# Graph and feature kernel: setup reordered, node copy moved by one superblock, part of the last sums taken ahead

## Chip, core and metric

One of the eight cores of a Trainium2 chip runs the kernel; its weights, features, edge lists and node table lie in the chip's memory at the start. The metric is the device time of one execution in microseconds (us). The engines are named as in the profile: PE is TensorE, DVE is VectorE, ACT is ScalarE, POOL is GpSimd and SP is SyncE, which only issues transfers; "SPq", "ACTq" and "POOLq" are the instruction queues of those engines.

## What is computed

There are E = 125000 edges, N = 62500 nodes and D = 64 channels. A score is computed for every edge:

```
deg, norm               from the edge list (src, dst)
x = node_emb; out = x/4
3 times:  x = segment_sum(x[src] * norm, dst);  out += x/4
cate_emb = layer_norm(concat(cate_table[5 categories]) @ Wc + bc)
cxn      = batch_norm(cont_features)            (8 features)
cont_emb = layer_norm(cxn @ Wq + bq)
seq      = layer_norm(relu([cate_emb, cont_emb]) @ Wm + bm)
y        = [out[src], out[dst], seq] @ Wf + bf
```

As the last layer is linear, the kernel projects every node on two numbers before the three rounds, and keeps of `seq` only two values per edge: the product with the last weights (`num3`) and the variance (`var3`). The result is `ys + num3 * rstd(var3) + yd`, where `ys` and `yd` are the gathered sums of the source and of the destination.

## The kernel before

**Superblocks.** The edge features are worked off in 125 superblocks (`superblocks()`, L85) of 1000 edges, each in two blocks of 500. A superblock runs 50 steps v = 0 to 49 on every engine. In a step VectorE makes a one-hot matrix of one chunk of the categories (L1596; ScalarE makes the first chunk of each category, L1035 and L1044), and TensorE multiplies it with a slice of the table `T16` (L885). Into the steps the rest is placed by tables of step numbers (`AT_PE`, `AT_ACT`, `AT_DVE`, L142 on): the previous superblock's parts are added (L1544), squared (L987), their variances taken (L859), normalised (L993, L995, L1553), passed through relu (L1000), multiplied with `wm` (L865), given a bias (L1558) and squared and summed (L1007). All order between the engines is by hand-written semaphores; each engine runs its own program in order. VectorE may be 10 one-hot chunks ahead of TensorE (`RING`).

**Superblocks 1 to 11** pack the edge lists as well: VectorE takes the largest keys (`pack_steps`, L1320 and L1323) and makes one-hots of nodes for the degrees (`graph_tile`), which TensorE sums up (L817). In superblocks 1 to 10 TensorE projects nodes too (`project_nodes`, L829) at v = 10, 18, 26, 34 and 42 (`AT_NODES`), into the bank `psO`. VectorE copies the result out (`copy_nodes`, L1561 to L1566) at v = 47 of the same superblock (`AT_NODES_COPY`); before its first projection of the next superblock (v = 10) TensorE waits for that copy (`s_xev`, L825). SP loads the nodes' chunks (L534) behind TensorE's products.

In superblocks 1 to 12 some of the categories come otherwise, per the list `cats` of the plan: three in superblocks 1, 3, 5, 7 and 9, two in 2, 4, 6, 8, 10 and 11, one in 12. For each, GpSimd gathers table rows from memory with eight indirect transfers (`rows_of`, L621, issued by `gather`, L592), and TensorE adds them with eight products (`gathered_rows`, L838) at v = 24, 40 or 46 (`AT_CATS`). The gathers for a category can start once TensorE has used the buffer's last content (`t_rowsfree`).

**Setup.** Ahead of superblock 0 SP loads the table and `Wc`, then the continuous features (4.0 MB, `cont_f`, L477), then the small parameters one after the other (L480), the last of which is `bfb`. ScalarE's queue loads the categories (2.5 MB, `cate_i`, L940), the ends of the edges (L943) and `w4` (L947), sums each feature (L954), later the squares (L958), and takes two roundings of the features (L966). GpSimd casts the categories (L581), then takes the maximum over the partitions (L583). VectorE computes the table (L1157 to L1171), waits for all parameters (L1188), centres two of them, has the feature sums exchanged through TensorE (L1194 to L1199), waits for GpSimd's maximum and scales the table into `T16` (L1202 to L1209). Then it takes the features' first part (L1215), their rest (L1221), the constants of the edge lists (L1231 to L1244), the second rest (L1250), the feature weights (L1255 to L1265), a block of constants for the last layer (L1268 to L1280) and the round counts (L1284 to L1291). SP stores the cast categories (L498), loads those of superblock 0 (L505), stores the table rows (L525) and the three feature parts (L517), each of them when it is ready, and loads the features back (L510). `s_prep` (L1293) releases TensorE, ScalarE and GpSimd, and VectorE's first shift (L1540) begins superblock 0.

**The end.** After superblock 124 its rest is worked off stage by stage (L1106 and L1666): for each stage block 0, then block 1. With the last sums in `var3` ScalarE takes the logarithm and the exponential of all 1000 columns (L1111, L1113), VectorE does three sums over all columns (L1675, L1676, L1680) and SP stores `y` (L563). GpSimd gathers the sources' values in turns until shortly before the end (L746 on).

## Time and profile before

| what | value |
|---|---|
| median of three runs | 3557.42 us (3551.82 to 3573.47) |
| profiled execution | 3554.95 us, of it 3552.8 us span |
| busy, share of the span | PE 94%, DVE 89%, ACT 74%, POOL 77% |
| granted TensorE clock, mean of the span | 0.985 |
| instructions | 67238 |

The busy share counts an engine's own instructions; waits and transfers are not in it. A busy engine is not always the bounding one: the chain that ended last tells which. In the timeline a row's first number is its start in us from the span's begin, the second its duration, and in brackets stands how long the engine was idle before it and what released it.

### The profile page before, as it was taken

What the parts mean: (1) busy time and instruction counts of PE and PEld (TensorE: products, weight loads), DVE (VectorE), ACT (ScalarE), POOL (GpSimd) and SP (SyncE); (2) the same over time, 40 slices, a digit from 0 to 9 for tenths busy, and PEclk for the clock granted to TensorE, in tenths of its full rate; (3) what the DMA queues carried; (4) which work ended last, traced back from release to release, by engine and by line L of the source; (5) the groups of instructions that cost most, each with busy time, mean ns of one, the idle gap of its engine ahead of it and who ended that gap; (6) DMA issues with size and microseconds to landing.
All of it is one profiled execution on the core that took longest, in us unless ns stands there. A gap on an engine that the chain in (4) does not pass through costs nothing.

```text
span 3552.8 us, 67238 instructions
## 1 busy us (share of the span) xinstructions
PE 3330.2 (94%) x16112; PEld 1658.6 (47%) x16112; DVE 3160.5 (89%) x7156; ACT 2622.2 (74%) x5519; POOL 2734.1 (77%) x2034
## 2 busy tenths in 40 slices
PE   1788889998988999999999999999999999999998
PEld 0354444444544544444444444444444444444444
DVE  5978899988777699999999999999999999999997
ACT  3444457776977888787878787878777778787876
POOL 1668878874866778888888888888888888888886
PEclk9989999999999999999999999999999999999999
DMA  7434422222222222222122222122222122222221
GB/s 178 115 95 114 116 62 54 49 61 64 36 46 53 35 73 47 60 48 62 47 62 52 62 46 62 46 61 47 61 47 62 46 61 47 61 47 61 47 61 22
DMA packets 110110, 220.16 MB, mean 62 GB/s; under 512 B 76691, under 2 KB 82784, under 8 KB 93989
## 3 DMA queue, kind: packets, MB, share of 16 engines
q1 hardware_dynamic: 42375, 197.60, 16.9%
q0 software_dynamic: 66832, 17.65, 8.3%
q10 hardware_dynamic: 782, 3.50, 0.5%
q8 instruction: 50, 0.82, 0.1%
q14 instruction: 71, 0.58, 0.1%
HBM read 203.46 MB, written 13.04 MB: 61 GB/s over the span
## 4 chain that ended last, share of the span: by engine, by line
PE 85%; DVE 7%; issue 3%; ACT 2%; DMA 2%; POOL 1%; DVEq 0%; SPq 0%; ACTq 0%; POOLq 0%
PE bank L885 67%; PE bank L865 6%; PE bank L859 6%; PE bank L814 3%; PE bank L850 2%; DVE wide L1596 2%; PE bank L829 1%; POOL gath L592 1%; DMA wide<-in_cate 1%; DVE top L1320 1%; ACT oh_lo L1024 1%; PE bank L817 1%; DVE X L1544 1%; DVE keys L1323 1%; DVE oh_lo L1345 0%
## 5 line engine op out<-in xcount | busy, mean ns | idle before, releaser
L885 PE MATMUL bank<-wide,T 125*128 125x500 f16 x11780 | 2697.3, 376 | 67.7 <-DVE wide L1596 55.7
L1596 DVE TENSOR_SCALAR wide<-wide 125x1000 f16<-125x1000 f16 x5316 | 2310.4, 477 | 214.8 <-PE bank L885 201.9
L885 PEld LDWEIGHTS bank<-wide,T 125*128 125x128 f16 x11780 | 1122.9, 99 | 1467.1 <-issue 158.2
L592 POOL DMA_INDIRECT gs<-out_d,slot_src x946 | 1320.5, 1396 | 283.0 <-issue 273.5
L1044 ACT ACTIVATE wide<-dist,one 125x1000 f16<-125x1000 f16 x574 | 644.9, 1124 | 69.3 <-PE bank L885 42.9
L1035 ACT ACTIVATE dist<-wide 125x1000 f16<-125x1000 f16 x574 | 588.6, 1025 | 10.5 <-DVE wide L1540 7.6
L592 POOL DMA_INDIRECT wide<-T_d,slot_cate x240 | 323.6, 1349 | 117.4 <-issue 93.7
L981 ACT ACTIVATE wide<-bank,sc_i 64x500 f32<-64x500 f32 x250 | 165.8, 670 | 312.7 <-PE bank L885 312.7
L1000 ACT ACTIVATE wide<-wide,b,g 128x500 f32<-128x500 f32 x250 | 200.6, 802 | 168.9 <-DVE wide L1553 167.3
L592 POOL DMA_INDIRECT sqj<-dis_d,listmem x160 | 244.0, 1525 | 65.2 <-issue 59.1
L865 PEld LDWEIGHTS bank<-wm,wide 128*125 128x125 f32 x2000 | 261.1, 192 | 36.8 <-ACT wide L1000 2.9
L859 PE MATMUL bank<-SQ,blockones 128*128 128x500 f32 x500 | 257.4, 596 | 14.4 <-ACT wide L993 11.9
L699 POOL DMA_INDIRECT yd_d<-gdst,listmem x160 | 222.3, 1389 | 48.8 <-issue 48.8
L592 POOL DMA_INDIRECT gdst<-out_d,listmem x160 | 222.3, 1390 | 48.7 <-issue 48.7
L865 PE MATMUL bank<-wm,wide 128*125 128x65 f32 x2000 | 252.4, 270 | 3.0 <-ACT wide L1000 2.1
L592 POOL DMA_INDIRECT gath<-u_d,listmem x144 | 202.8, 1408 | 61.8 <-issue 43.0
L993 ACT ACTIVATE wide<-bank,eps 128x500 f32<-128x500 f32 x250 | 166.9, 667 | 101.4 <-PE bank L859 100.9
L1007 ACT ACTIVATE ZQ<-ZB 125x64 f32<-125x64 f32 x1000 | 239.0, 240 | 0.0
L987 ACT ACTIVATE SQ<-X 128x500 f32<-128x500 f32 x250 | 152.6, 612 | 100.7 <-DVE X L1544 100.7
L1544 DVE SCALAR_TENSOR_TENSOR X<-bank,sc_i,wide 64x500 f32<-64x500 f32 x250 | 181.6, 727 | 43.9 <-ACT wide L981 32.2
L1540 DVE TENSOR_SCALAR wide<-wide,pidx 125x5000 f16<-125x5000 f16 x125 | 192.1, 1537 | 1.2 <-issue 1.1
L1553 DVE TENSOR_TENSOR wide<-X,wide 128x500 f32<-128x500 f32 x250 | 166.8, 667 | 27.7 <-ACT wide L995 26.9
(232 smaller groups left out, 2222.1 us busy)
## 6 DMA issues: line engine op xcount, KB each, us to landing
wide<-cate_d SPq DMA_DIRECT2D x125, 1220.7 KB
nodemem<-in_node SPq DMA_DIRECT2D x50, 312.5 KB, 3.2
gs<-out_d,slot_src POOLq DMA_INDIRECT x946
wide<-cxp_d SPq DMA_DIRECT2D x750, 15.6 KB
cxp_d<-wide SPq DMA_DIRECT2D x6, 875.0 KB
wide<-T_d,slot_cate POOLq DMA_INDIRECT x240, 4.0
wide<-in_cont SPq DMA_DIRECT2D x1, 3500.0 KB
u_d<-nodemem POOLq DMA_DIRECT2D x3, 875.0 KB, 4.5
```

What stands on the lines that cost most here:

```text
L592: G.indirect_dma_start(out=out, out_offset=None, in_=table, in_offset=bass.IndirectOffsetOnAxis(index, 0)).then_inc(done, 16)
L699: G.indirect_dma_start(out=yd_d, out_offset=bass.IndirectOffsetOnAxis(packed[:, 2, t:t + 1], 0), in_=gdst[:, t:t + 1], in_offset=None, bou ...
L859: mm(psCV[:, 0:BLK], lhsT=blockones[:, :], rhs=SQ[b][:, :], start=True, stop=True).then_inc(t_V, 1)
L865: last = mm(psZ[0:P, t * (D + 1):(t + 1) * (D + 1)], lhsT=R[b][:, t * P:(t + 1) * P], rhs=wm[:, :], start=True, stop=True, skip_group_chec ...
L885: ins = mm(psA[q][b][:, 0:BLK], lhsT=T16[:, j, c, :], rhs=onehot[kt % RING][:, b * BLK:(b + 1) * BLK], start=kt == 0, stop=kt == count - 1 ...
L1000: A(R[b], SD[b], ACT.Relu, scale=g12[:, :], bias=b12[:, :]).then_inc(t_R, 1)
L1007: last = A(ZQ[b][:, t, :], ZB[b][:, t, 0:D], ACT.Square, accum_out=var3[:, ds(i * TILES + (b * TB + t), 1)])
L1035: A(dist[k % 2][:, :], cate_b[q][:, c, :], ACT.Abs).then_inc(t_dist, 1)
L1044: A(onehot[0], dist[k % 2][:, :], ACT.Relu, scale=-1.0, bias=one[:, :]).then_inc(t_ohf, 1 + len(cats) if last else 1)
L1540: V.tensor_scalar(cate_b[q], cate_b[q], pidx[:, 0:1], None, ALU.subtract).then_inc(t_cm, 1)
L1544: V.scalar_tensor_tensor(X[q][b][0:D, :], psA[q][b][0:D, 0:BLK], sc_i[0:D, 0:1].bitcast(f32), lo_part[b], ALU.mult, ALU.add).then_inc(t_x, 1)
L1596: made = V.tensor_scalar(onehot[kt % RING], cate_b[q][:, c, :], float(P * jj), None, ALU.is_equal)
```

## The change

1. Setup: ScalarE loads `w4` first, waits until the features are in, and only then issues the loads of the categories and the ends. GpSimd takes the table's maximum before it casts the categories. VectorE scales the table before it waits for the parameters, and does the block of constants for the last layer right behind the centring, ahead of the exchange of the feature sums.
2. The node copy of superblock r+1 is done by VectorE at v = 4 of superblock r+2 instead of at v = 47 of its own. There are ten copies before and after.
3. End: `MOST` = 992 columns, all but those of the last superblock, get their logarithm behind `lo_copy` and their exponential behind the squares of the last superblock; VectorE does two of their sums between the normalising and the bias, and the third behind the bias. The eight other columns follow at the end. The constant `k0` is added to `yd` behind `add_parts`.

```diff
+MOST = E // P - SB // P
-AT_NODES_COPY = 47
+AT_NODES_COPY = 4
@@ gpsimd
+            pool.wait_ge(s_tmax, 1)
+            G.partition_all_reduce(tmax[:, 1:2], tmax[:, 0:1], 128, RMAX).then_inc(s_tall, 1)
             pool.wait_ge(s_cate, 32)
             G.tensor_copy(cate_h, cate_i).then_inc(s_cateh, 1)
-            pool.wait_ge(s_tmax, 1)
-            G.partition_all_reduce(tmax[:, 1:2], tmax[:, 0:1], 128, RMAX).then_inc(s_tall, 1)
@@ scalar
-            act.wait_ge(s_tabT, 16)
+            act.wait_ge(s_w4, 1)
...
+            act.wait_ge(s_cont, 32)
             for a, b in HEADS:
                 act.dma_start(cate_i[a:b, :], cate[a:b, :]).then_inc(s_cate, 16)
...
-            act.wait_ge(s_w4, 1)
...
-            act.wait_ge(s_cont, 32)
             for f in range(CONT):
@@ scalar, the end
+            for b in range(NB):
+                lo_copy(i, q, b)
+            act.wait_ge(t_zq, (NSB - 1) * NB + PRIME)
+            A(var3[:, 0:MOST], var3[:, 0:MOST], ACT.Ln, scale=1.0 / D, bias=eps[0:P, :]).then_inc(s_fs, 1)
+            for b in range(NB):
+                square(i, q, b)
+            act.wait_ge(s_fs, 1)
+            A(var3[:, 0:MOST], var3[:, 0:MOST], ACT.Exp, scale=-0.5).then_inc(s_fs, 1)
...
@@ vector, setup
...
             dve.wait_ge(s_par, 16 * NPAR)
             centre(bqr[:, :], 1, D)
             centre(wq6[:, :], XROWS, D)
             dve.sem_inc(s_bqp, 1)
+            centre(wm[:, 0:D], 128, D)
...
             dve.wait_ge(s_sqs, CONT)
@@ vector, body
-                    if project is not None and v == AT_NODES_COPY:
-                        copy_nodes(project, graph[1])
+                    if graph and graph[0] == 0 and graph[1] and v == AT_NODES_COPY:
+                        copy_nodes(graph[1] - 1, graph[1] - 1)
@@ vector, the end
+            for b in range(NB):
+                add_parts(i, q, b)
             dve.wait_ge(s_ydl, 16)
             link(V.tensor_scalar(yd, yd, k0[:, 1:2], None, ALU.add))
+            for b in range(NB):
+                normalise(i, q, b)
+            def sums(a, b, done):
+                dve.wait_ge(s_fs, done)
+                link(V.tensor_tensor(num3[:, a:b], num3[:, a:b], var3[:, a:b], ALU.mult))
+                return V.tensor_tensor(num3[:, a:b], num3[:, a:b], yd[:, a:b], ALU.add)
+            link(sums(0, MOST, 2))
+            for b in range(NB):
+                last_bias(i, b)
...
-            V.tensor_tensor(ys, ys, num3[:, :], ALU.add).then_inc(s_y, 1)
+            V.tensor_tensor(ys[:, 0:MOST], ys[:, 0:MOST], num3[:, 0:MOST], ALU.add)
+            link(sums(MOST, COLS, 4))
+            V.tensor_tensor(ys[:, MOST:COLS], ys[:, MOST:COLS], num3[:, MOST:COLS], ALU.add).then_inc(s_y, 1)
```

## Rows read from the trace of the kernel before

**Rows 1.** The page's part 4: the chain that ended last, its share of the span by engine.
```profile
PE 85%; DVE 7%; issue 3%; ACT 2%; DMA 2%; POOL 1%; DVEq 0%; SPq 0%; ACTq 0%; POOLq 0%
```

**Rows 2.** The timeline of the setup, 0 to 104: start, duration, engine, line, operation, idle before and releaser.
```profile
19.08 3.49 DVE L1171 TENSOR_REDUCE tmax<-listmem 125x1 f32<-125x3200 f32 x1
...
40.64 1.04 ACT L954 ACTIVATE sqj<-wide 125x1000 f32<-125x1000 f32 x1 [27.66 <-DMA wide<-in_cont]
40.97 4.35 POOL L581 CAST wide<-wide 125x5000 f16<-125x5000 int32 x1 [36.35 <-DMA wide<-in_cate]
...
47.06 0.21 DVE L1145 TENSOR_REDUCE wsum<-bqr 1x1 f32<-1x64 f32 x1 [23.16 <-DMA bfb<-in_bf]
...
50.95 1.13 ACT L958 ACTIVATE sqj<-wide,bstat 125x1000 f32<-125x1000 f32 x1 [1.06 <-DVEq L1199]
51.14 0.28 SPq L505 DMA_DIRECT2D wide<-cate_d  x1
51.18 0.38 POOL L583 PARTITION_ALL_REDUCE tmax<-tmax  x1 [5.86 <-issue]
...
60.53 7.17 SPq L525 DMA_DIRECT2D T_d<-T  x6
60.60 2.69 DVE L1215 TENSOR_SCALAR wide<-wide,bstat 125x1000 bf16<-125x1000 f32 x4
...
78.48 6.96 ACT L966 ACTIVATE wide<-wide 125x4000 bf16<-125x4000 f32 x2
...
85.75 8.79 DVE L1250 TENSOR_TENSOR wide<-wide 125x4000 f32<-125x4000 f32 x2
...
97.26 0.22 DVE L1145 TENSOR_REDUCE wsum<-wm 128x1 f32<-128x64 f32 x1
...
100.75 0.16 DVE L1280 TENSOR_TENSOR k<-k,bfb 125x1 f32<-125x1 f32 x1
...
103.22 1.52 DVE L1540 TENSOR_SCALAR wide<-wide,pidx 125x5000 f16<-125x5000 f16 x1 [1.10 <-issue]
```

**Rows 3.** The copy's line L1566: what its engine sat idle for, us and times.
```profile
  PE bank L829: 26.9, 10
```

**Rows 4.** The timeline of GpSimd from 255 to 430: gathers of table rows.
```profile
255.98 1.20 POOL L592 DMA_INDIRECT wide<-T_d,slot_cate  x1 [10.49 <-PE bank L838]
...
293.89 1.29 POOL L592 DMA_INDIRECT nodemem<-T_d,slot_cate  x1 [0.31 <-issue]
...
426.81 1.19 POOL L592 DMA_INDIRECT nodemem<-T_d,slot_cate  x1 [0.30 <-issue]
```

**Rows 5.** The timeline of the end.
```profile
3543.33 1.13 ACT L1111 ACTIVATE var<-var,eps 125x1000 f32<-125x1000 f32 x1
...
3545.63 1.20 DVE L1675 TENSOR_TENSOR num<-num,var 125x1000 f32<-125x1000 f32 x1 [1.49 <-ACT var L1113]
...
3549.32 0.77 SPq L563 DMA_DIRECT2D out_y<-keys  x2
```

**Rows 6.** DMA traffic from 6 to 24.
```profile
DMA packets 175, 4.62 MB, mean 256 GB/s; under 512 B 0, under 2 KB 0, under 8 KB 0
```

**Rows 7.** Windows of 76:80 and 196:232: length, busy of each engine, granted clock, DMA share, GB/s.
```profile
76.00:80.00 4.00, 0.32 (x2) 0.24 (x2) 3.31 (x6) 3.01 (x3) 0.00 (x0) 1.00 0.05 20
...
196.00:232.00 36.00, 30.17 (x153) 18.79 (x152) 26.13 (x74) 14.26 (x36) 28.98 (x24) 0.81 0.42 105
```

**Rows 8.** The timeline of VectorE around the first node copy.
```profile
160.08 0.26 DVE L1566 COPY xnode<-bank 125x100 f32<-125x100 f32 x1 [2.97 <-PE bank L829]
...
164.43 1.10 DVE L1596 TENSOR_SCALAR wide<-wide 125x1000 f16<-125x1000 f16 x2
```

**Rows 9.** Groups of TensorE from 133 to 500: busy, mean ns, idle before and releasers.
```profile
L885 PE MATMUL bank<-wide,T 125*128 125x500 f16 x572 | 169.6, 397 | 38.7 <-DVE wide L1596 37.9 <-ACT wide L1044 0.3
```

**Rows 10.** The timeline of TensorE: gathered rows of superblocks 5 and 9, the last category.
```profile
299.52 0.60 PE L838 MATMUL bank<-ident,nodemem 125*128 125x125 f16 x8
...
429.58 0.61 PE L838 MATMUL bank<-ident,nodemem 125*128 125x125 f16 x8
```

More of the change, by code:

```diff
@@ L936, in _ @@
             A = nc.scalar.activation
-            act.wait_ge(s_tabT, 16)
-            for a, b in HEADS:
-                act.dma_start(cate_i[a:b, :], cate[a:b, :]).then_inc(s_cate, 16)
-            for k, x in enumerate((src_e, dst_e)):
-                for a, b in HEADS:
-                    act.dma_start(ends[a:b, k, :], x[a:b, :]).then_inc(s_ends, 16)
             act.wait_ge(s_w4, 1)
@@ L950, in _ @@
             act.wait_ge(s_cont, 32)
+            for a, b in HEADS:
+                act.dma_start(cate_i[a:b, :], cate[a:b, :]).then_inc(s_cate, 16)
+            for k, x in enumerate((src_e, dst_e)):
+                for a, b in HEADS:
+                    act.dma_start(ends[a:b, k, :], x[a:b, :]).then_inc(s_ends, 16)
             for f in range(CONT):
@@ L1105, in _ @@
             i, q = NSB - 1, (NSB - 1) % 2
-            for step in (lambda b: lo_copy(i, q, b), lambda b: square(i, q, b), lambda b: rstd(i, b), lambda b: relu(i, b),
-                         lambda b: last_square(i, b)):
+            for b in range(NB):
[6 more added lines that the diff above has]
+            A(var3[:, 0:MOST], var3[:, 0:MOST], ACT.Exp, scale=-0.5).then_inc(s_fs, 1)
+            for step in (lambda b: rstd(i, b), lambda b: relu(i, b), lambda b: last_square(i, b)):
                 for b in range(NB):
                     step(b)
-            act.wait_ge(s_fin, 1)
-            A(var3[:, :], var3[:, :], ACT.Ln, scale=1.0 / D, bias=eps[0:P, :]).then_inc(s_fs, 1)
-            act.wait_ge(s_fs, 1)
-            A(var3[:, :], var3[:, :], ACT.Exp, scale=-0.5).then_inc(s_fs, 1)
+            act.wait_ge(t_zq, NSB * NB + PRIME)
+            A(var3[:, MOST:COLS], var3[:, MOST:COLS], ACT.Ln, scale=1.0 / D, bias=eps[0:P, :]).then_inc(s_fs, 1)
+            act.wait_ge(s_fs, 3)
+            A(var3[:, MOST:COLS], var3[:, MOST:COLS], ACT.Exp, scale=-0.5).then_inc(s_fs, 1)
         @block.vector
@@ L1209, in _ @@
             dve.sem_inc(s_t16, 1)
+            dve.wait_ge(s_par, 16 * NPAR)
+            centre(bqr[:, :], 1, D)
+            centre(wq6[:, :], XROWS, D)
+            dve.sem_inc(s_bqp, 1)
+            centre(wm[:, 0:D], 128, D)
+            link(V.tensor_tensor(gw[:, :], v3[:, 0, :], v3[:, 2, :], ALU.mult))
+            link(V.tensor_tensor(wtmp[:, :], wm[:, 0:D], gw[:, :], ALU.mult))
+            link(V.tensor_reduce(wm[:, D:D + 1], wtmp[:, :], AX.X, ALU.add))
+            link(V.tensor_copy(brow[:, 0:D], v3[0:P, 3, :]))
+            centre(brow[:, 0:D], P, D)
+            link(V.tensor_tensor(wtmp[0:P, :], brow[:, 0:D], gw[0:P, :], ALU.mult))
+            link(V.tensor_reduce(brow[:, D:D + 1], wtmp[0:P, :], AX.X, ALU.add))
+            link(V.tensor_tensor(wtmp[0:P, :], v3[0:P, 1, :], v3[0:P, 2, :], ALU.mult))
+            link(V.tensor_reduce(k0[:, 0:1], wtmp[0:P, :], AX.X, ALU.add))
+            link(V.tensor_tensor(k0[:, 1:2], k0[:, 0:1], bfb[:, :], ALU.add))
+            dve.wait_ge(s_sqs, CONT)
+            dve.sem_inc(s_bs, 1)
+            dve.wait_ge(s_bt, 1)
+            V.tensor_scalar(bstat[:, 0, :], psS[0:P, 0:CONT], 1.0 / E, None, ALU.mult)
+            link(V.tensor_scalar(bstat[:, 2, :], psS[0:P, 0:CONT], -1.0 / E, None, ALU.mult))
+            dve.sem_inc(s_bmean, 1)
             dve.wait_ge(s_cateh, 1)
@@ L1665, in _ @@
             i, q = NSB - 1, (NSB - 1) % 2
-            for step in (lambda b: add_parts(i, q, b), lambda b: normalise(i, q, b),
-                         lambda b: last_bias(i, b)):
-                for b in range(NB):
-                    step(b)
-            dve.wait_ge(t_zq, NSB * NB + PRIME)
-            dve.sem_inc(s_fin, 1)
+            for b in range(NB):
+                add_parts(i, q, b)
             dve.wait_ge(s_ydl, 16)
             link(V.tensor_scalar(yd, yd, k0[:, 1:2], None, ALU.add))
-            dve.wait_ge(s_fs, 2)
-            link(V.tensor_tensor(num3[:, :], num3[:, :], var3[:, :], ALU.mult))
-            link(V.tensor_tensor(num3[:, :], num3[:, :], yd, ALU.add))
+            for b in range(NB):
[7 more added lines that the diff above has]
+                last_bias(i, b)
             for h in range(2):
```

23 lines of the change are left out of this document (1 added, 22 removed).

## The prediction

> **What bounds the kernel now.** I read the chain that ended last first [rows 1]: TensorE holds 85% of it, so what is won before the superblocks or in their VectorE waits is kept only if TensorE really starts or resumes earlier. Then the timeline of the setup [rows 2]. TensorE's superblocks begin with VectorE's 103.22 row; up to there VectorE sets the pace. It is idle for 23.16 us until 47.06, behind the last parameter, which is queued on SP after the features; only then come the sums' exchange, the table's scaling (up to 60.60) and the feature splitting. Third, the ten superblocks 1 to 10 that pack the edge lists: VectorE stood idle 26.9 us in ten waits in front of the node copy [rows 3]. Fourth, the gathers of GpSimd in these superblocks [rows 4]; fifth the end [rows 5].
>
> **1. Setup.** The forecast starts from VectorE's maximum at 19.08+3.49 = 22.6 [rows 2].
> - GpSimd's all-reduce now comes before its cast. Its 5.86 us of idle before it [rows 2] is not explained by a wait, so I count it after 22.6: the maximum is out at 22.6+5.9+0.4 = 28.9. It could be hidden in the wait (0) or be paid again at each return from a cast (twice 5.86); the first would give the maximum at 23.0, the second would put the cast 5.86 later.
> - Scaling takes what it takes now, from the all-reduce's end at 51.6 to the store's issue at 60.53, 8.9 us [rows 2], and 0.3 for the release: done at 38.1. Then the centring behind the parameters (six small instructions from 47.06, 1.4) and the moved block (97.26 to 100.91, 3.7, fourteen instructions): 43.2.
> - Features: 125 x 8000 x 4 bytes = 4.0 MB. Between 6 and 24 us both queues together moved 4.62 MB in 18 us, 256 GB/s [rows 6]. With the features alone on the engines they are in at 6.1+15.6+about 2 = 24, instead of 40.6. ScalarE then issues six loads (3 us, as it does now at the start) and has its table load of 1.3 behind these, no longer in the wait. Eight sums from 28.3 at 1.16 each end at 37.6, so VectorE at 43.2 does not wait for them. The means are out after the exchange with TensorE, 1.0: 44.2, where ScalarE's squares began at 50.95.
> - Categories: 2.5 MB need 9.8 us after the issue at 25, plus the parameters' share of the engines. Bounds: in at 35, or as late as the end of the present load stage, 44. I take 39, cast (4.35) done at 43.4. So it is hidden, by 0.8, behind VectorE; if not, up to 4.
> - The splitting (L1215) starts at 44.2 instead of 60.60: 16.4 earlier. Its successors keep their pace (ScalarE's squares, 10.0 from 44.3, stay ahead of L1221), and the 3.7 moved block is gone from behind L1250. So VectorE's chain could give 20.1.
> - What comes late next is SP. It waits for the cast, stores the categories (from the cast's end at 45.32 to the next load's issue at 51.14, 5.8), loads them back, then issues the table stores (7.17) and the first feature stores. Table stores could begin at 49.6 instead of 60.53, but behind a 1.25 MB broadcast load just issued (5 us). The feature stores have to land before ScalarE overwrites the part (L966); the engines were through with them by 76, 16 us after 60.53 [rows 2, 7]. New: 49.6+5+16 = 70.6 at the most for both halves, 67 for the first, where ScalarE would want it at 78.48-16.2 = 62.3. Part 1 then is ready at 70.6, and VectorE, through its keys at 69.5, waits 1.1 for it. L966 and L1250 take 3.5 and 4.3 per half, so the third and fourth L966 are out at 83, before VectorE's last constants at 84. Setup ends at 84.1: **19 us earlier** than 103.22, between 13 and 22 by the bounds above.
>
> The trace shows 5.86 before the first all-reduce. The Trainium skill, GPSIMD Engine Reference, section Instruction dispatch, says the first call to a freshly loaded library pays about 6 us with no visible instruction; the row agrees, and it says nothing of a second payment.
>
> The moved block on VectorE now runs (39.5 to 43.2) beside GpSimd's cast (39 to 43.4); in the trace they never overlap [rows 2], so its price is 0 to 4.35. I take 0 to 1. The Trainium skill, SBUF — State Buffer, section Who interferes with whom, says a VectorE instruction with two SBUF inputs and a GpSimd instruction that reads SBUF exclude one another for the whole instruction. By it the block waits out the cast and the setup gains 15, not 19.
>
> **2. The node copy.** It leaves v=47 and comes at v=4 of the next superblock. There TensorE's last node product (v=42) must be through. VectorE needs some 4.4 us from v=48 to v=4 (from the copy's end at 160.3 to the one-hots at 164.43 and beyond), and its wait was 2.7 on the mean (26.9/10), 2.97 the first time [rows 3, 8], so it doesn't wait there. The copy itself (0.26) stays. TensorE reads the result's freedom at v=10 only, so nothing is behind it. VectorE then holds TensorE up: in front of the one-hot products TensorE idled 37.9 us for VectorE from 133 to 500 [rows 9], 3.4 per superblock, and ScalarE's squares, which wait for VectorE's sums, would come earlier too. So nearly all of 2.7 per superblock can be turned into time, 25 in all, if nothing else takes over.
>
> Something does. GpSimd issues 24 and 16 row gathers in turn. From 255.98 to 428.0 it issued 104 of them and waited for nothing: 172.0/104 = 1.65 us each, 66.2 per pair of superblocks [rows 4]. TensorE's two pairs from 299.52 to 429.58 took 65.0 each [rows 10]. The rows for superblock 5 were issued at 295.2, 4.3 before use; those for superblock 9 at 428.0, 1.6 before. GpSimd is at its limit already. It can gain only where it waited: the 10.49 at 255.98 shrinks by what TensorE has won until then, three waits of 2.7, of which I take 95%: 7.7. Then superblock 9's last gathered product comes 7.7 earlier and not more. The two copies behind it count in full again, as GpSimd has 16 gathers there in a 33 us superblock: 2 x 2.7 x 0.95 = 5.1. **Sum 13 us**; at half effect 7; 25 if gathers did not bind.
>
> SP's node loads wait for TensorE's products, not for the copy, and shift with them.
>
> **3. The end.** Now 43.33 to 49.32: two activations of 1000 columns (the first 1.13), three sums of 1.20, then the store [rows 5]; 6.0. New: two activations and three sums of 8 columns, about 0.2 each with their releases: 1.3. Saved 4.7. Against it: Ln of 992 columns goes ahead of the first square (1.1), Exp ahead of the first rstd (estimated together at 1.4), and VectorE does its two sums (2.4) before the bias, of which I take half to be in its idle time: the bias comes 2.6 later. The add of the gathered sources lies beside ScalarE's last squares. **2 us**, bounds 0 and 4.
>
> **Sum.** 19+13+2 = 34 from 3554.95 (span 3552.8): 3521. The runs' median, 3557.42, is 2.5 above the profiled execution, and they spread from 3551.8 to 3573.5, so the answer in runs is 3521 to 3524; I give 3522.
>
> **The rivals.**
> - A. Gathers don't bind (they start earlier, or go faster than 1.65): the copy gives 25, the sum is 46, **3510** in runs. For it: TensorE's gaps behind the copy, 3.4, are larger than the 2.7. Against: 104 gathers without one wait. 0.17.
> - B. The load of the all-reduce's code is paid again at the cast, or the cast and the moved block exclude each other, or the categories land at 44: setup 13, copy at half, 7, end 1: 21, **3536**. Against: the margins above are small but on three different resources. 0.27.
> - C. Slower: TensorE, ahead of the gathers, stands idle before v=24 and v=46 and its granted clock falls. Already 196 to 232 was granted 0.81 [rows 7], and there TensorE was busy 30.17 us. A superblock at 0.5 for half of its 30 us would cost 7.5; over ten, 75, less 34 won: 41 slower, **3598**. It decides from 3.4 us per superblock on. Against: superblock idle time falls, and the lower clock followed VectorE-bound gaps. 0.05.
> - D. The copy change does nothing, since VectorE meets its next wait at the bias 2.7 later: 19+2 = 21, 3536 too. Against: TensorE's 37.9 us of waiting for one-hots [rows 9] lies right behind the copies. 0.06.
>
> **How the numbers follow.** My forecast keeps 0.45. Range 3506 to 3545: it takes in A and reaches past B and D. A measurement can tell about 1%, 36 us: 3522 is only just short of it. A and under half of the forecast (0.26 of its 0.45) give faster 0.43; the rest of it, B and D, 0.52; slower, C and a little of others, 0.05.
>
> **What would show it.** VectorE's first shift (L1540) at 84, splitting at 44, L966's first at 67; no idle before the copy; GpSimd's wait in superblock 4 near 2 to 5 us instead of 10.49 and, new, TensorE waiting for gathered rows from superblock 7 on; the last store 4 us after the last square. Wrong would be a splitting that waits for the cast, or a TensorE that never waits for rows.

## The result, and the profile after

| | before | after |
|---|---|---|
| median of seven runs, us | 3557.42 (3549.54 to 3573.47) | 3524.05 (3522.00 to 3539.88) |
| span of the profiled execution, us | 3552.8 | 3521.1 |
| granted TensorE clock, mean | 0.985 | 0.981 |

The ratio is 0.9905, with a 95% interval of 0.9888 to 0.9922: 33 us faster, where the forecast was 3522 and the range 3506 to 3545. The medians differ by 33.4 and the two spans by 31.7; the ledger below is that of the spans.

| part | forecast | measured | read from |
|---|---|---|---|
| setup | 19 | 13.8 | VectorE's first shift at 89.41, before at 103.22 [rows 2] |
| superblocks 1 to 12, node copy | 13 | 16.8 | TensorE's last gathered product of superblock 12, 424.0 after the first shift before, 407.1 after |
| last low copy to the store of `y` | 2 | 1.1 | 18.65 before, 17.51 after |
| sum | 34 | 31.7 | |

What lies between superblock 12 and the last low copy was not changed: 3003.5 before and 3003.6 after. In the experiments it came to as much as 3009.4. So an effect of under some 6 us is read from its own part of the trace; in the time of a whole run it drowns.

**Setup.** The timeline of the changed kernel from 22 to 90, in the order of time (columns as in [rows 2]; line numbers are those of the changed kernel):

```profile
22.84 0.62 POOL L582 PARTITION_ALL_REDUCE tmax<-tmax  x1 [18.23 <-DVE tmax L1177]
...
27.59 1.05 ACTq L946 DMA_DIRECT2D wide<-in_cate  x2
...
28.53 3.49 DVE L1200 TENSOR_TENSOR T<-listmem,T 125x3200 f16<-125x3200 f32 x1
...
31.88 1.04 ACT L953 ACTIVATE sqj<-wide 125x1000 f32<-125x1000 f32 x1
...
37.19 0.16 DVE L1222 TENSOR_TENSOR k<-k,bfb 125x1 f32<-125x1 f32 x1
...
40.84 4.35 POOL L584 CAST wide<-wide 125x5000 f16<-125x5000 int32 x1 [17.38 <-DMA wide<-in_cate]
...
45.15 2.88 POOL L586 DMA_DIRECT2D slot_cate<-in_cate_tiles  x2
45.23 3.95 DVE L1236 TENSOR_SCALAR wide<-wide,bstat 125x1000 bf16<-125x1000 f32 x4 [3.14 <-POOL wide L584]
...
49.33 2.69 DVE L1236 TENSOR_SCALAR wide<-wide,bstat 125x1000 bf16<-125x1000 f32 x4
...
51.81 13.08 SPq L526 DMA_DIRECT2D T_d<-T  x6
...
64.94 23.91 SPq L518 DMA_DIRECT2D cxp_d<-wide  x12
...
72.01 6.96 ACT L965 ACTIVATE wide<-wide 125x4000 bf16<-125x4000 f32 x2 [7.65 <-DMA cxp_d<-wide]
```

The all-reduce follows VectorE's maximum at once. The parameters, the scaled table and the moved block are done at 37.3. The categories land at 40.8, and the split waits for their cast. The table stores then keep SP busy for 13.08 us, so the first feature stores land late and ScalarE stands before L965 for 7.65 us. VectorE pays for it in its longest waits of 40 to 90 (us in total, times, longest):

```profile
DVE bstat L1228 <- PE bank L788: 4.5, 1, 4.5
DVE wide L1271 <- ACT wide L965: 4.1, 1, 4.1
DVE wide L1236 <- POOL wide L584: 3.1, 1, 3.1
```

The first of the three cost nothing: it ended at 41.85, and the cast ended later.

**The node copy.** Its group in the changed kernel, to be held against [rows 3]; behind the second bar its engine's idle time, then the count:

```profile
L1572 DVE COPY xnode<-bank 125x100 f32<-125x100 f32 x10 | 2.4, 245 | 4.1 <-PE bank L830 4.1
```

The waits fell from 26.9 us to 4.1. Where they turned into time, and where not, is seen between the last gathered products of superblocks 1, 5, 9 and 12:

| stretch | before | after | gain |
|---|---|---|---|
| first shift to superblock 1 | 57.74 | 57.10 | 0.64 |
| 1 to 5 | 138.56 | 129.12 | 9.44 |
| 5 to 9 | 130.06 | 129.96 | 0.10 |
| 9 to 12 | 97.59 | 90.94 | 6.65 |

So four superblocks in the middle gave nothing although their copy waits were gone. The windows of those stretches in the changed kernel (length, busy of PE, PEld, DVE, ACT, POOL, granted clock, DMA share, GB/s):

```profile
146.51:213.82 67.31, 60.47 (x317) 37.85 (x316) 57.82 (x161) 30.43 (x70) 52.11 (x41) 0.85 0.44 108
213.82:275.63 61.81, 56.52 (x318) 35.75 (x317) 54.57 (x153) 30.43 (x70) 49.61 (x38) 0.89 0.47 117
275.63:341.13 65.50, 52.14 (x318) 32.97 (x316) 59.87 (x166) 30.44 (x70) 52.99 (x42) 0.95 0.50 126
341.13:405.59 64.46, 61.16 (x317) 38.60 (x317) 52.88 (x148) 30.43 (x70) 52.56 (x40) 0.81 0.39 98
```

Before, the two pairs behind [rows 10] were 64.8 and 65.3 long with TensorE busy 53.2 and 53.4 of them, both at a clock of 0.97. Now in the one TensorE is busy 52.1 and waits 6.7 for gathered rows; in the other it is busy 61.2 with the same 317 products, at a clock of 0.81. The two look different in the trace and are of nearly the same length; which limit each stands at is asked below.

**The end.** VectorE in the changed kernel:

```profile
3509.87 1.18 DVE L1682 TENSOR_TENSOR num<-num,var 125x992 f32<-125x992 f32 x1
3511.09 1.19 DVE L1683 TENSOR_TENSOR num<-num,keys 125x992 f32<-125x992 f32 x1
3512.31 0.43 DVE L1564 TENSOR_TENSOR ZB<-bank,brow 125x260 f32<-125x260 f32 x1
3514.84 0.43 DVE L1564 TENSOR_TENSOR ZB<-bank,brow 125x260 f32<-125x260 f32 x1 [2.10 <-PE bank L866]
```

Both early sums lie right ahead of block 0's bias (L1564, 3512.31). They delay it by little: the product for which it waits anyhow ended at 3511.92. TensorE's rows of the end, before and after (L859 and L860 are the variances, L865 and L866 the products with `wm`):

```profile
3532.81 1.11 PE L859 MATMUL bank<-SQ,blockones 128*128 128x500 f32 x2 [1.97 <-ACT SQ L987]
...
3537.97 1.09 PE L865 MATMUL bank<-wm,wide 128*125 128x65 f32 x8 [2.11 <-ACT wide L1000]
```

```profile
3502.97 2.04 PE L860 MATMUL bank<-SQ,blockones 128*128 128x500 f32 x2 [2.64 <-ACT SQ L986]
3505.86 2.01 PE L860 MATMUL bank<-SQ,blockones 128*128 128x500 f32 x2 [0.86 <-ACT wide L992]
3509.98 1.94 PE L866 MATMUL bank<-wm,wide 128*125 128x65 f32 x8 [2.11 <-ACT wide L999]
```

Counted from the last low copy, the bias of block 0 comes at 12.16 instead of 8.42, 3.74 later. Of that 0.68 is the logarithm ahead of the squares and 0.36 the sums. The other 2.7 is TensorE's clock: two pairs of variances (2.04 and 2.01 for 1.11 and 1.08) and the product (1.94 for 1.09) ran at 0.50, where the kernel before had 1.00. From the last logarithm to the store it is 1.2 instead of 6.0, 4.8 less.

### The profile page after: what moved, and what is told of

Read it like the earlier page. It is cut to its first block, busy times and chain, and to the rows that moved or that the text cites. A ratio compares the mean times of both kernels' runs of the same rounds, so it can differ in the third digit from the quotient of the medians.

```text
span 3521.1 us, 67241 instructions
## 1 busy us (share of the span) xinstructions
PE 3337.5 (95%) x16112; PEld 1670.3 (47%) x16112; DVE 3158.7 (90%) x7159; ACT 2622.9 (74%) x5521; POOL 2730.0 (78%) x2034
## 4 chain that ended last, share of the span: by engine, by line
PE 84%; DVE 6%; POOL 4%; issue 2%; DMA 2%; ACT 2%; SPq 0%; DVEq 0%; ACTq 0%
PE bank L886 67%; PE bank L860 6%; PE bank L866 5%; PE bank L815 3%; PE bank L851 2%; POOL wide L593 2%; DVE wide L1602 1%; POOL gath L593 1%; ACT oh_lo L1023 1%; POOL nodemem L593 1%; DMA wide<-in_cont 1%; PE bank L830 1%; DVE X L1550 0%; DVE oh_hi L1376 0%; PE bank L818 0%
## 5 line engine op out<-in xcount | busy, mean ns | idle before, releaser
L1043 ACT ACTIVATE wide<-dist,one 125x1000 f16<-125x1000 f16 x574 | 644.9, 1124 | 70.6 <-PE bank L886 43.5
L593 POOL DMA_INDIRECT sqj<-dis_d,listmem x160 | 246.0, 1537 | 65.3 <-issue 58.9
L866 PEld LDWEIGHTS bank<-wm,wide 128*125 128x125 f32 x2000 | 264.3, 194 | 38.6 <-ACT wide L999 3.6
L860 PE MATMUL bank<-SQ,blockones 128*128 128x500 f32 x500 | 257.4, 596 | 13.8 <-ACT wide L992 10.1
L866 PE MATMUL bank<-wm,wide 128*125 128x65 f32 x2000 | 255.6, 272 | 3.4 <-ACT wide L999 2.1
L1546 DVE TENSOR_SCALAR wide<-wide,pidx 125x5000 f16<-125x5000 f16 x125 | 193.2, 1546 | 1.2 <-issue 1.1
```

The lines of the kernel that those rows point to most:

```text
L593: G.indirect_dma_start(out=out, out_offset=None, in_=table, in_offset=bass.IndirectOffsetOnAxis(index, 0)).then_inc(done, 16)
L860: mm(psCV[:, 0:BLK], lhsT=blockones[:, :], rhs=SQ[b][:, :], start=True, stop=True).then_inc(t_V, 1)
L866: last = mm(psZ[0:P, t * (D + 1):(t + 1) * (D + 1)], lhsT=R[b][:, t * P:(t + 1) * P], rhs=wm[:, :], start=True, stop=True, skip_group_chec ...
L1043: A(onehot[0], dist[k % 2][:, :], ACT.Relu, scale=-1.0, bias=one[:, :]).then_inc(t_ohf, 1 + len(cats) if last else 1)
L1546: V.tensor_scalar(cate_b[q], cate_b[q], pidx[:, 0:1], None, ALU.subtract).then_inc(t_cm, 1)
```

## The experiments

All ratios are against the kernel before, run on the same chip. "First shift" is VectorE's first L1540 of the kernel before (L1546 in the changed one), "to 12" the time from there to superblock 12's last gathered product (424.0 before, 407.1 after), "tail" the time from the last low copy's start to the store of `y` (18.65 before, 17.51 after).

### The three parts by themselves

The first kernel has only the setup's hunks of the change, the second only the copy's, the third only the end's.

> The kernel before with the setup's reordering alone. My theory: the setup is a term of its own, 13.8 us (VectorE's first shift at 89.4 instead of 103.2), and the rest of the kernel only moves along: 13 to 15 faster, with the copy's wait in front of the node copies still at 27 us in ten. Rival: part of the gain behind 89.4 comes from the setup too, because GpSimd starts its gathers against another phase of TensorE; then more than 18. Second rival: gathers eat some of it, less than 10.

> The kernel before with the node copy one superblock later alone. Theory: the wait of 26.9 us in ten disappears, TensorE's last gathered product of superblock 7 waits for GpSimd's gathers by 4 to 8, and the whole kernel gains 15 to 18. Rival (VectorE meets its next wait instead): under 5. Rival (the gathers never bind): 25.

> The kernel before with the 992 columns ahead alone. Theory: from the last superblock's first low copy to the store 17.5 instead of 18.65, 1.1 faster, not to be told from no change in the runs. Rival: the later bias and the longer idle time of TensorE cost as much as the shorter sums win, 0 or slightly slower.

| | ratio (95%) | span | first shift | to 12 | tail |
|---|---|---|---|---|---|
| setup alone | 0.9954 (0.9931 to 0.9977) | 3549.9 | 90.8 | 432.1 | |
| copy alone | 0.9948 (0.9930 to 0.9967) | 3538.2 | 103.0 | 407.7 | |
| end alone | 0.9988 (0.9968 to 1.0007) | 3564.7 | | 432.8 | 17.3 |

Within their intervals the parts add up: 16.4, 18.5 and 4.3 us of 3557, together 39, against 33 for all three, and the intervals of the parts reach 6 us or more to either side. The end alone is not to be told from no change. The copy acts on its own as in the whole change (407.7 for 407.1). Where the old copy stays, "to 12" is anywhere from 424 to 433 between profiled executions with all gathers, and the kernel before, at 424.0, is the lowest of them; with the new place and all gathers it is 407 to 408 in four kernels, and 404, 410 and 414 in the others. So the 16.8 of the ledger is what one pair of executions shows, and others would have shown 17 to 26. By stretches it is steadier. From superblock 1 to 5 the three kernels with the old copy and all gathers took 136.7 to 138.6 and the seven with the new one 125.2 to 131.1; from 9 to 12 they took 97.6 to 98.0 and 88.8 to 91.7. From 5 to 9 the old copy took 130.1 twice and 138.6 once, with the setup alone, at a clock of 0.90, and the new one 129.6 to 130.2, or 134.9 with the relu behind. The setup's hunks leave the copy's waits at 31.6 in ten.

In the copy-only kernel the stretch from 5 to 9 is again 130.1 long, and TensorE waits for no rows at all in it, where I had expected a wait of 4 to 8: it is busy 119.4 instead of 106.5, and its waits for one-hots fell from 14.5 to 2.2. What VectorE gave, 12.3, TensorE took itself, 12.8 more busy time. Here is a place where the clock fell, in the copy-only kernel; a stall of 2.4 us ends at 334.84:

```profile
334.84 0.59 PE L850 MATMUL bank<-wide,wqx 48*64 48x500 bf16 x1 [2.40 <-issue]
```

The windows around it, columns as above:

```profile
317.00:333.00 16.00, 14.55 (x82) 8.12 (x80) 15.49 (x43) 5.92 (x9) 12.95 (x11) 1.00 0.55 143
333.00:353.00 20.00, 18.16 (x68) 12.31 (x69) 13.73 (x40) 9.81 (x28) 16.34 (x13) 0.50 0.34 84
353.00:357.00 4.00, 4.00 (x37) 2.94 (x36) 2.58 (x8) 0.00 (x0) 3.08 (x4) 0.93 0.25 56
```

With the stall the granted clock falls from 1.00 (2.4 GHz) to 0.50 (1.2 GHz), stays there for 20 us in which TensorE is busy for 18.2, and comes back. The kernel before has that stall in the same superblock and falls too, but for about 4 us:

```profile
350.00:354.00 4.00, 3.68 (x20) 2.92 (x21) 2.98 (x11) 3.23 (x5) 3.39 (x3) 0.63 0.16 36
```

The stall's cause is in ScalarE's order. Its relu (L1000) stands at step 15 and waits for VectorE's normalising; behind it in its queue stands the reading of the variances at step 17, and for that the feature product of step 21 waits. The profile names no releaser for that wait ("issue"); that this order is its cause is shown by the edit of the relu further down, with which the wait is gone.

```profile
332.45 0.80 ACT L1000 ACTIVATE wide<-wide,b,g 128x500 f32<-128x500 f32 x1 [4.02 <-DVE wide L1553]
333.16 1.02 ACT L1035 ACTIVATE dist<-wide 125x1000 f16<-125x1000 f16 x1
334.09 0.66 ACT L993 ACTIVATE wide<-bank,eps 128x500 f32<-128x500 f32 x1
```

### Do the gathers bind?

```diff
# half the gathers (the category sums take the neighbouring tile's rows)
-                    for t in range(TILES):
+                    for t in range(0, TILES, 2):
                         gather(rowsT[g][:, t, :], T16_d[g], ...
# relu behind (another kernel)
-AT_ACT = dict(lo=(0, 1), ..., rstd=(12, 17), relu=(15, 20), ...
+AT_ACT = dict(lo=(0, 1), ..., rstd=(12, 17), relu=(18, 20), ...
```

Half the gathers in the changed kernel:

> The changed kernel with every second gather of table rows left out (TensorE uses the even tiles' rows twice, so its products and their number stay, and the scores of the odd tiles are not the reference's). GpSimd then needs 33 us for a pair of superblocks instead of 65. Theory G (GpSimd's gathers set the pace of superblocks 5 to 9, as I forecast): a pair falls from 65 to 60 or less, and the kernel is 8 to 12 faster than the changed one. Theory C (what the copy set free in superblocks 5 to 9 was eaten by TensorE's clock: idle for one-hots fell from 14.5 to 2.2, but its busy time in 130 us rose from 106.6 to 119.4 and the granted clock fell from 0.97 to 0.83): the pairs stay at 63 to 65, only the 6.7 of waiting for gathered rows in superblock 7 goes, and the kernel is 0 to 5 faster.

Relu behind, in the changed kernel with all its gathers:

> The changed kernel with ScalarE's relu of block 0 one place behind the rstd of block 1 (step 18 instead of 15), so that the rstd, for which TensorE's feature product waits, no longer stands behind a relu that waits for VectorE. Theory C: the stalls of 2.4 in front of the feature product in superblocks 3, 5, 7 and 9, behind which the granted clock falls to half, go, and the edge list superblocks become 5 to 15 shorter. Theory G: the stalls go, but GpSimd keeps the pace at 65 per pair; under 3. Either way the relu later by 0.7 in the ordinary superblocks could cost up to 0.1 each, 10 in all, if it reaches TensorE's product.

Half the gathers in the kernel before, and both edits together in the changed kernel:

> The kernel before, in which GpSimd gathers only every second tile of rows in superblocks 1 to 12 (the product uses the neighbour's rows, so the categories' sum is not the reference's). Theory: before the change the gathers were just not binding (1.6 to 4.3 us of slack), the node copy was; so halving them gives at most 4 us: first shift at 103, third-category products of superblock 12 at 420 to 424 after it (424.0), ratio 0.999 to 1.000, and the node copy still waits 27 us in ten. Rival: the 14 us that the same edit gave the changed kernel do not come from the bound of GpSimd's issue but from what its gathers take of the shared engines and memory; then the kernel before gains about 14 us as well, ratio 0.996.

> The changed kernel with every second tile of rows gathered (the sum is not the reference's) and relu at steps 18 and 20 instead of 15 and 20. Relu later alone freed TensorE (busy 102 of 130 us) but gained nothing because the gathers kept the pace. Theory: with the gathers out of the way the freed TensorE counts: superblock 12's product at 380 to 387 after the first shift (392 with half gathers alone, 407 changed), 5 to 12 us of span below 3507.9. Rival: VectorE's one-hot matrices are next in line, and 392 stays within 2.

| kernel | ratio (95%) | span | to 12 | 5 to 9 | PE busy in it | clock in it |
|---|---|---|---|---|---|---|
| before | 1 | 3552.8 | 424.0 | 130.1 | 106.5 | 0.97 |
| before, half gathers | 0.9992 (0.9975 to 1.0008) | 3568.9 | 435.3 | 136.1 | 119.0 | 0.87 |
| changed | 0.9905 (0.9888 to 0.9922) | 3521.1 | 407.1 | 130.0 | 113.3 | 0.88 |
| changed, relu behind | 0.9905 (0.9882 to 0.9927) | 3522.8 | 404.1 | 134.9 | 107.2 | 0.90 |
| changed, half gathers | 0.9860 (0.9830 to 0.9890) | 3507.9 | 392.2 | 119.4 | 110.9 | 0.90 |
| changed, both | 0.9804 (0.9775 to 0.9834) | 3487.6 | 374.3 | 114.0 | 106.6 | 0.94 |

Read from below. With both edits the changed kernel is 36 us faster by the medians and 33.5 by the spans, of which 32.8 lie in "to 12". I had expected 5 to 12 us from the relu on top of half gathers and it gave 20. Each alone gives less than its share: half gathers 14, more than either theory had, and the relu nothing. With the relu alone TensorE's two longest waits of the stretch 5 to 9 tell why; they end in front of superblock 7's and superblock 9's last gathered products:

```profile
340.54 1.02 PE L839 MATMUL bank<-ident,nodemem 125*128 125x125 f16 x8 [8.33 <-DMA nodemem<-T_d,slot_cate]
...
405.15 1.02 PE L839 MATMUL bank<-ident,nodemem 125*128 125x125 f16 x8 [7.92 <-DMA nodemem<-T_d,slot_cate]
```

The 5.6 us of stalls before the feature product are gone and TensorE needs 107.2 busy us (the 102 of 130 in the expectation of both edits is a window with 604 of the 633 products). But it waits 20.9 for gathered rows, 16.2 in these two and 4.7 in three shorter ones. So GpSimd's pace caps that stretch, as forecast. With half gathers alone no wait for rows is left, and the clock decides: its two pairs took 63.9 us at 0.84 and 55.5 at 0.97. At 0.84 that is only 0.9 less than the 64.8 which pairs with all gathers take at the same clock. So the changed kernel has **two limits at nearly one height**: GpSimd's gathers, 64.6 us for the pair 7 to 9 in which TensorE with the relu behind waited 7.9 for them, and TensorE with its spells at half clock, up to 63.9. With both out of the way:

```profile
260.76:374.79 114.03, 106.60 (x634) 67.17 (x633) 105.98 (x307) 61.46 (x140) 53.50 (x41) 0.94 0.43 116
```

In the kernel before, half the gathers gave nothing in runs. Its VectorE waited more in front of the node copy, 43.5 us for 26.9, and the time stayed:

```profile
L1566 DVE COPY xnode<-bank 125x100 f32<-125x100 f32 x10 | 2.6, 262 | 43.5 <-PE bank L829 43.5
```

That its profiled execution is 16 us longer than that of the kernel before is not the edit's doing: its twelve runs spread from 3542.9 to 3571.1, and the profiled one was the slowest.

It does not follow that GpSimd had time to spare in the kernel before. The eight gathers of superblock 9's last category took 2.7 to 4.3 us to land, and TensorE's weight load waited for them, so both stood at the same point:

```profile
429.58 0.44 PEld L838 LDWEIGHTS bank<-ident,nodemem 125*128 125x128 f16 x8 [0.60 <-DMA nodemem<-T_d,slot_cate]
```

With half of them the pair from 5 to 7 took 62.5 us instead of 64.8, with the same 53.2 of busy time at the same clock of 0.97; the next pair took 73.6 instead of 65.3, at 0.79 for 0.97. So the gathers were about level with the rest there as well, and the clock hid the little that they gave back. This is read from one execution of each. The relu was not moved in the kernel before, and what that is worth there is open.

### The setup's stores, and the end

```diff
# table first: SP stores the table before it waits for the cast
+            sp.wait_ge(s_t16, 1)
+            for k, c in enumerate(CATS):
+                for a, b in HEADS:
+                    sp.dma_start(T16_d[k]..., T16[a:b, :, c, :]).then_inc(s_t16st, 16)
             sp.wait_ge(s_cateh, 1)
...
# end ahead: the 992 columns' logarithm, exponential and two sums
# before the last superblock's low copies and parts
-            for b in range(NB):
-                lo_copy(i, q, b)
             act.wait_ge(t_zq, (NSB - 1) * NB + PRIME)
             A(var3[:, 0:MOST], ... ACT.Ln ...)
-            for b in range(NB):
-                square(i, q, b)
             A(var3[:, 0:MOST], ... ACT.Exp, scale=-0.5)
-            for step in (lambda b: rstd(i, b), ...
+            for step in (lambda b: lo_copy(i, q, b), lambda b: square(i, q, b), lambda b: rstd(i, b), ...
```

> The changed kernel with SP's six stores of the table ahead of its wait for the cast categories, so that the broadcast load of the categories and the feature stores follow without them. Theory: the changed kernel's setup lost 5 to 6 of the forecast 19 because the table stores stood behind the broadcast load and took 13.1 to issue instead of 7.2, and ScalarE waited 7.65 and VectorE 4.05 for the first feature part to be stored: here both waits fall under 1.5, the first shift comes at 83 to 85 and the kernel is 4 to 6 faster than the changed one, 36 to 38 faster than before. Rival: the transfers themselves are the limit (same bytes in the same time), then the wait only moves to the category load or to the later parts and the gain is under 2.

> The changed kernel with Ln, Exp and the first two sums of the 992 columns ahead of the last superblock's low copies and parts, into the 4.7 and 3.8 us in which ScalarE and VectorE stand idle there. Theory: the change kept 2.4 of its 4.7 us out of its own reach by putting them into the last chain; from the low copy's start to the store 17.5 becomes 13.5 to 14.5 in the trace, 3 to 4 less. Rival: the logarithm's wait for the previous superblock's last squares, or VectorE's sums, delay the last low copy, and under 1 is won.

The third kernel has both and, besides, GpSimd's load of the tiles' categories (`slot_c`) ahead of its cast:

> Candidate: the changed kernel with the table stores ahead of the cast's wait, GpSimd's load of the categories' tiles ahead of its cast, and the 992 columns ahead of the last chain. The load of tiles beside VectorE's splitting made its first half 3.95 instead of 2.69; moved, that is 2.7 again. Theory: first shift at 83.5 to 84.5, the store 3 to 4 earlier behind it: 8 to 10 faster than the changed kernel, about 3514 to 3516. Rival: the earlier load of tiles delays the features (24 us) and all behind: then first shift no earlier than 85.1.

| | ratio (95%) | span | first shift | tail |
|---|---|---|---|---|
| table first | 0.9903 (0.9881 to 0.9925) | 3517.6 | 85.06 | |
| end ahead | 0.9917 (0.9893 to 0.9941) | 3523.7 | | 13.8 |
| both and the tiles' load first | 0.9894 (0.9870 to 0.9917) | 3521.5 | 89.0 | 13.8 |

Table first in its own trace:

```profile
32.13 12.66 SPq L500 DMA_DIRECT2D T_d<-T  x6
...
66.40 6.96 ACT L965 ACTIVATE wide<-wide 125x4000 bf16<-125x4000 f32 x2 [2.40 <-DMA cxp_d<-wide]
```

The table stores lie in SP's idle time, ScalarE's wait shrinks from 7.65 to 2.40, VectorE's wait in front of L1271 vanishes, and the first shift comes at 85.06. That is the cause of the largest part of the setup's missing time, shown. It is 4.3 us in the setup's own part (85.1 to 86.3 in three kernels with this order of the stores, 88.9 to 90.8 in six with the other) and nothing in runs, where 4 to 6 had been expected. One reason: this kernel's superblock 7 doesn't wait for rows, as that of the changed kernel does for 6.7 us, but its clock there is 0.84 for 0.95, and the pair from 5 to 7 takes 65.4 for 65.5. A wait was traded for the clock, once more.

With the tiles' load first the categories come late, the rival to that edit: the cast starts at 45.63 and the first shift at 89.0, the gain of the table stores gone again. In runs it is not faster than the changed kernel, where 8 to 10 us had been expected.

```profile
23.32 3.85 POOL L584 DMA_DIRECT2D slot_cate<-in_cate_tiles  x2
45.63 4.35 POOL L586 CAST wide<-wide 125x5000 f16<-125x5000 int32 x1 [18.46 <-DMA wide<-in_cate]
...
50.02 2.69 DVE L1232 TENSOR_SCALAR wide<-wide,bstat 125x1000 bf16<-125x1000 f32 x4 [8.09 <-POOL wide L586]
```

The last row is the splitting's first half, with that load no longer beside it: 2.69 us, where it took 3.95 beside the load.

### A better version

Table first and end ahead, without the tiles' load; and the same with two gathered categories in superblock 7 instead of three:

```diff
-        plan += [(1, [dict(cats=(0, 1) if r % 2 else (0, 1, 2), graph=(0, r), project=r)])]
+        plan += [(1, [dict(cats=(0, 1) if r % 2 or r == 6 else (0, 1, 2), graph=(0, r), project=r)])]
```

> The changed kernel with two edits: the table stores are issued ahead of the wait for the cast categories, and in the end logarithm, exponential and two sums over the 992 columns are put ahead of the last superblock's low copies and parts (not the slot load, which cost the setup its gain before). Theory that both add up: first shift at 85.1 (89.4 in the changed kernel), last low copy's start to store 13.9 us (17.5), so 8 us of span fewer than the changed kernel: 3513, in runs ratio about 0.988 against the kernel before. Rival: the rest of the 112 superblocks in between differs by up to 5 us from one profiled execution to the next and TensorE's clock gives part back, so the ratio is 0.990 again as in the changed kernel, although first shift and end are as said.

> The first kernel of this batch, in which superblock 7 has two gathered categories instead of three: 96 gathers for 104 from superblock 4's to 9's. Theory of the gathers' pace: 8 x 1.65 = 13 us of GpSimd are won, against five more one-hot chunks on VectorE (about 2.8 us) and ten products more for eight fewer on TensorE: superblock 12's product at 398 to 402 after the first shift (407), span 5 to 9 below the first kernel's, ratio about 0.986. Rival: VectorE and TensorE pay the whole of it back in superblock 7 and 8, and it is within 2 us of the first kernel.

| | median | ratio (95%) | first shift | to 12 | tail |
|---|---|---|---|---|---|
| table first, end ahead | 3519.67 | 0.9888 (0.9867 to 0.9909) | 86.3 | 413.6 | 15.7 |
| and two in superblock 7 | 3515.12 | 0.9872 (0.9849 to 0.9895) | 86.1 | 410.0 | 13.9 |

The profiled executions of both were the slowest of their runs (3530.4 and 3522.8), so what follows from their traces tells what can be lost, and not the usual case. In the first the tail missed its expected 13.9, since the last superblock's second pair of variances and its first product with `wm` were at half clock (2.01 and 1.94 us, 1.08 and 1.09 in the second).

The medians are 4 and 9 us below the changed kernel's, in the order expected, but the intervals overlap with its 0.9888 to 0.9922: the second is probably faster, and this is not shown. It misses its expectation, too, with 410.0 for 398 to 402 "to 12": with eight gathers fewer GpSimd waited 1.0 and 5.0 us for TensorE, at 326 and 357, so there it was no longer the limit.

Most of that miss stands ahead of it: in both kernels superblock 1's last gathered product comes 65.8 after the first shift, 57.9 with table first alone. The window from the first shift to it, in the first kernel:

```profile
86.30:152.06 65.76, 57.30 (x243) 30.82 (x244) 56.38 (x157) 28.14 (x48) 45.05 (x34) 0.84 0.39 101
```

and in table first:

```profile
85.06:142.99 57.93, 49.46 (x244) 26.28 (x245) 55.14 (x153) 28.16 (x48) 42.05 (x32) 0.94 0.44 113
```

The same products and the same waits (3.4 for ScalarE's one-hots, 2.5 and 2.6 for VectorE's, 2.4 before the feature product), 7.8 us more of busy time, and a clock of 0.84 for 0.94. The clock took back as much as table first and end ahead bring together. The one thing not run is the relu behind together with fewer gathered categories, to which the table of the gathers points.

## Why the prediction was right, and where it was not

**The sum** fell within 2 us of the median (3522 for 3524.05). Part of that is luck: two errors of opposite sign met, 5 too much in the setup and 4 too little in the copy, and the 4 rests on the one execution of the kernel before. The rivals A (3510), B (3536), C and D lie outside what was measured; of B and C parts of the mechanism were there.

**Setup, 19 for 13.8: the step "what comes late next is SP" had the right place and the wrong size.** Point by point:
- The all-reduce's 5.86 was counted behind 22.6. It was not paid there (22.84 in the first fence): the bound "hidden in the wait" was the true one. A second payment delayed nothing, since the cast began as the categories landed, 40.84. The Trainium skill, GPSIMD Engine Reference, section Instruction dispatch, has about 6 us for a first call with no visible instruction; this trace doesn't show them as idle time between two instructions, which fits a payment inside its wait of 18 us. The table was ready 6 us sooner than forecast and it was worth nothing, since SP took it only after the cast.
- Features in at 27.6 instead of 24, categories at 40.84 instead of 39. So the split waited for the cast until 45.23 instead of starting at 44.2: 1.0. A splitting that waits for the cast was one of the forecast's own signs of being wrong, and the cast was not hidden by 0.8 as worked out.
- Its first half took 3.95 instead of 2.69, beside GpSimd's issue of the tiles' load (45.15 to 48.03): 1.3. No price of mine had this overlap. With the load moved ahead of the cast the same half took 2.69 (50.02 in that kernel's fence), and it took 3.95 in eight kernels with the load beside it. The table's scaling took 1.89 without the load and, beside it, 2.18 in that kernel and 2.87 in the kernel before.
- SP: stores from 51.81 instead of 49.6, and 13.08 instead of 7.17 for the issue. VectorE waited 4.1 in front of L1271 where 1.1 was forecast: 3.0. Table first confirms it.
- Together 5.3, the whole difference between 84.1 and 89.41.
- The moved block ran from 33.70 to 37.35, over before the cast began. So the rival in which the two exclude one another could not show itself. Its 15 is close to the 13.8, but for a reason that did not occur. The rule that the prediction had from the Trainium skill, SBUF — State Buffer, section Who interferes with whom, is for two instructions that meet, and no run here tests it for this block.

**The node copy, 13 for 16.8: right in shape.** The copy's waits went (26.9 to 4.1). From superblock 1 to 5 it gave 9.4 (7.7 forecast), from 5 to 9 0.1 (0), from 9 to 12 6.65 (5.1); 0.6 more lies ahead of the first copy and is not its doing. The forecast let the gathers bind after three copies, in superblock 4, and GpSimd's wait there did shrink to almost nothing, from 10.49 [rows 4] to 1.21, where 2 to 5 had been forecast to be left:

```profile
230.33 1.36 POOL L593 DMA_INDIRECT wide<-T_d,slot_cate  x1 [1.21 <-PE bank L839]
```

Behind it GpSimd waits for nothing up to superblock 9, before as after. What was too small is the price of the three: counted from superblock 1's last gathered product, the product that frees those rows came 10.9 earlier, 3.6 a copy for the 2.6 taken, and at superblock 5 it was 9.4. These gains are uneven, 2.7, -0.8, 9.0 and -1.5 us from one superblock to the next, and the clock changes in between, so the price of a single copy is not shown. The two behind superblock 9 gave 3.3 each, nearer to the 3.4 that TensorE idled for one-hots per superblock [rows 9]. The step "gathers take over" was the right number, and its premise "GpSimd is at its limit already" holds even more sharply than was worked out: the 1.6 us that superblock 9's rows were ahead did not count their landing, which takes at least 2.7, and the weight load at 429.58 did wait for them. But it was half of the reason. The forecast said that TensorE would wait for rows from superblock 7 on; it did so once, 6.73 at 341.13, when the categories' broadcast load had been issued at 333.94, right behind the last gather. Elsewhere TensorE did not wait because its clock had fallen, 0.97 to 0.88, and to 0.83 with the copy alone, and its longer busy time filled what the copies had set free; with the stalls gone, in the kernel with the relu behind, it waited 20.9 for rows. The fall of the clock is rival C's, which had been given 0.05 and a price large enough to end slower than before, though C let it follow idle time in front of the gathered rows and here it followed the stall before the feature product. It came at less than half of that price: 12.8 us of busy time in four superblocks with the copy alone, where C has 7.5 for each. A chance on "C in part, no gain in the middle" was missing.

**The end, 2 for 1.1.** The saving was right, 4.8 for 4.7. The term "the bias comes 2.6 later" was too small and had the wrong parts: 3.7, of which the logarithm and the sums made 1.0 and TensorE's lower clock, which it did not have, 2.7. Where the first pair of variances still ran at full clock (1.11 us in table first), the tail was 16.8, a gain of 1.8. The end alone reads 17.3, end ahead 13.8: with the 992 columns off the path altogether it is worth almost 5.

## What to carry to other kernels

When one wait is removed and nothing gets faster, look for a second limit at nearly the same height before undoing anything, and remove both at once: here half the gathers gave 14 us, the relu 0, and both 36. Read the busy time of the same number of instructions next to the granted clock, since a clock that falls turns idle time into busy time and hides in the busy share. And when a producer is moved earlier, follow its result into the queue that carries it away: the table was ready 28 us earlier (32.0 for 60.5) and its stores began 8.7 us earlier, behind those of the categories, until they were moved ahead of the wait.

## What the runs showed of the hardware that was not expected

- After the same 2.4 us stall of TensorE the granted clock was at half for about 13 us (211 to 224) and for about 4 us (351 to 355) in the kernel before, and for 20 us with the copy alone. In the first superblocks of the two last kernels it was 7.8 us dearer than in table first with the same waits. So the length of such a spell isn't set by the waits alone; what sets it stays open, and with it the price of any stall to within some 8 us.
- In eight pairs of superblocks of the kernels with the new copy and all gathers, the pair took 64.8 (64.76 to 64.83) at 0.82 to 0.84, with no wait of TensorE for rows. It is also the pace of GpSimd, 40 gathers at 1.62. In three pairs of kernels with the old copy it was 64.8 to 64.9 too, at a clock of 0.97, so the length does not come from the lower clock alone. Nothing in the traces ties the one to the other, and why both agree so closely is open.
- Six stores of the table took SP 7.17, 12.66, 13.08 and 17.16 us to issue. The busy share of the DMA engines doesn't order them: it was 0.65, 1.00, 0.53 and, from 24 to 46, 1.00. The three longer ones had loads in flight, and no run tests this.
- Gathers landed in 2.8 us at the least in this stretch, and the last one took 7.5 when a broadcast load was issued behind it. Tile `nodemem` in the changed kernel, GpSimd's transfers from 322 to 343:

```profile
DMA to landing us min/median/max: 2.8/3.6/7.5
```
